# Identity matmuls on TensorE in the waits at the start and at the stage changes of a three-layer language-model tower

## The chip, the cores and the metric

One Trainium2 chip runs the program on all 8 of its cores at once, without any exchange between them. Each core has TensorE (PE, matmuls and transposes), VectorE (DVE), ScalarE (ACT), GpSimd (POOL) and SyncE (SP, which here only issues DMAs). The metric is the device time of one execution, in microseconds, which is that of the slowest core. Before the change it is 488.74 us (median of 3 runs, 487.93 to 489.35).

## The reference

Four sequences of 512 token ids go through three layers; the width is 512 throughout.

```
h = token_layer(ids)              # one-hot + sinusoid positions, then 4 single-head causal attentions
h = h + attention(layernorm(h))   # 16 query heads and 2 key heads of 32, rotary, biases, output projection
h = h + block(layernorm(h))       # rmsnorm, 16 query / 4 key heads of 128, rotary, output projection,
                                  # then 8 experts of width 256, the best 2 of each token, all 8 computed
```

Everything is float32. The result is (4, 512, 512).

## The kernel before

Two cores share a sequence. Both compute the token layer and the first attention for all 512 rows (four tiles of 128); from the third layer on each core owns two tiles of rows ("slots"). Precision is kept by splitting each float32 operand into a high and a low part of type fp32r, so that `product` (lines 66 to 72) is three matmuls (low times high, high times low, high times high). Transposes are TensorE passes against the identity `ident` and take plain float32, and so does the matmul of the first attention's probabilities with its values (L624).

The program has five stages, one after the other, each a block with one instruction stream for each engine:

- `token_stage`: software-pipelined slots over 16 units (4 layers of 4 tiles). TensorE starts when `ident`, `mask` and `share` have arrived (L192). Late in it, the first tile of the next stage is already projected.
- `attention_stage`: 64 units (4 tiles of 16 heads), with projection, rotation, the transposes of the probabilities and the output projection `out(j, g)` of a tile (three matmuls of 512 columns for each of 4 groups) set into the slots by a table of steps. DVE splits the third layer's weights meanwhile, POOL makes their low parts.
- `block_project`: normalises the rows, transposes them and projects queries, keys and values; the order stands in the list `steps`.
- `block_attend`: 32 units, one for each head and slot, and the output projection, whose weights are loaded and split here.
- `experts`: gates, up- and down-projections of 8 experts, weights loaded into 5 places, split by ACT, DVE and POOL.

Between two stages every engine drains: each reports to POOL when its last instruction has completed, POOL waits for all of them and then lets all go on. So whichever engine is last sets the beginning of the next stage, and with it the issue of that stage's DMAs (for instance `ln1` in `block_project`, the second expert's weights in `experts`). Within a stage, engines wait for each other by semaphores, and TensorE runs its stream strictly in the written order.

In `attention_stage` the last tile's output projection waits for `o_lo` (POOL), after `apply`, the matmul with the values. In `block_project` TensorE's first work is the transposes of `XN` (L1023, wait for `normed`), then the queries; its last are the transposes of the keys ("k", L1038), with waits for the rotated rows. In `block_attend` TensorE begins with `score` and ends with `out`. In `experts` it begins with the transposes of `XN` (L1541) and then waits for `x_lo`.

Of the kernel before, what the change touches and what calls it, by code (L numbers as in the profile page):

```python
# [23 lines left out]
P = 128  # L24
# [49 lines left out]

def token_stage(nc, H, const, eps, eps_ok, load_const, weights, moments, first, tok_w, ids_dram, pos_dram, iota_dram):
# [18 lines left out]
    with nc.cleanup_on_exit(), ExitStack() as ctx:  # L94
# [25 lines left out]
        w_in, w_hi, w_lo = [m.sem(f"w_in{i}") for i in range(2)], m.sem("w_hi"), [m.sem("w_lo_first"), m.sem("w_lo")]  # L120
        ids_ok, enc, enc_hi, enc_lo = m.sem("ids_ok"), m.sem("enc"), m.sem("enc_hi"), m.sem("enc_lo")
# [38 lines left out]
        def _(pool):  # L160
# [9 lines left out]

            for j in range(QT):
                lower(j + 1, 0, j)
# [14 lines left out]
        def _(pe):  # L187
            pe.wait_ge(const_ready, 48)
# [94 lines left out]
            slots(slot)  # L283

# [119 lines left out]
def attention_stage(nc, H, const, eps, eps_ok, weights, moments, moments_out, first, blk):  # L404
# [38 lines left out]
    with ExitStack() as ctx:  # L443
# [126 lines left out]
        def _(pe):  # L570
# [64 lines left out]
            def out(j, g):  # L635
                if g == 0:
                    pe.wait_ge(o_lo, j + 1)
                    free(y_uses, ("out", j))
                mm = product(pe, Y_bank[:], (O_h[:, g], O_l[:, g]), (Wo_h[:, g], Wo_l[:, g]), g == 0, g == GROUPS - 1)
                if g == GROUPS - 1:  # L640
                    mm.then_inc(wo_done, 1)
# [14 lines left out]
            slots(slot, project)  # L656

# [227 lines left out]
def block_project(nc, H, const, eps, moments, blk, own, ln1_dram, norm_dram, cos_dram, sin_dram, cosq_dram, sinq_dram, share, masks):  # L885
# [12 lines left out]
    with ExitStack() as ctx:  # L898
# [71 lines left out]

        @block.sync
        def _(sp):
            sp.dma_start(ln1[:], ln1_dram.partition_broadcast(P)).then_inc(ln1_in, 16)
            sp.dma_start(norm[:], norm_dram.partition_broadcast(P)).then_inc(tabs_in, 16)
            for t, dram, dram_q in ((cos, cos_dram, cosq_dram), (sin, sin_dram, sinq_dram)):
                sp.dma_start(t[:, 0:SLOTS], dram_q.rearrange("(j p) d -> p j d", p=P)).then_inc(tabs_in, 16)
                sp.dma_start(t[:, SLOTS:], dram.rearrange("(j p) d -> p j d", p=P)).then_inc(tabs_in, 16)
            masks.load(sp)
# [17 lines left out]
        def _(pe):  # L996
# [20 lines left out]

            for what, n, i in steps:
# [11 lines left out]
                if what == "kv":  # L1030
                    pe.wait_ge(x_lo, x_done_at("x", SLOTS + n, 0))
                    projection(bank(what, n, 0), SLOTS + n, blk.KEYS).then_inc(k_done, 1)
                    projection(bank(what, n, 1), SLOTS + n, blk.VALUES).then_inc(v_done, 1)
                if what in ("q", "k"):
# [5 lines left out]

        def bank_of(what, n, c):
            return banks[uses.index((what, n, c)) % BANKS]
# [173 lines left out]
def block_attend(nc, const, eps, own, ew, wo_dram, masks):  # L1216
# [17 lines left out]
    with ExitStack() as ctx:  # L1234
# [53 lines left out]
        def _(pe):  # L1288
# [44 lines left out]
            slots(slot)  # L1333

# [148 lines left out]
def experts(nc, const, own, ew, out):  # L1483
# [8 lines left out]
    with ExitStack() as ctx:  # L1492
# [44 lines left out]
        def _(pe):  # L1537
            for t in range(T):
# [35 lines left out]

            pe.wait_ge(x_lo, T)
# [216 lines left out]
```

## Time and profile before

| | us |
|---|---|
| median of 3 runs (lowest to highest) | 488.74 (487.93 to 489.35) |
| the profiled execution, its own time | 489.27 |
| its span, the slowest core (core 5) | 487.2 |
| spans of the 8 cores | 482.2 to 487.2 |
| PE busy on core 5 | 388.0 (80%) |
| DVE, ACT, POOL busy | 294.6, 238.0, 165.4 |

The span runs from the first to the last instruction of a core; the execution's own time is 2.07 us longer. "PEclk" is the clock that the chip granted to TensorE, as a share of the full 2.4 GHz; it stands at 1.00 or at 0.50 (1.2 GHz), and a value between them is a mean over a stretch that holds both. The column shows 1.00 too ahead of the first clock record, so in the first 20 us or so the clock has to be read from the durations of the matmuls. The ends of matmuls are modelled: of two in a row, the distance of their starts tells what one costs.

### The profile page before, as it was taken

The page shows a single profiled execution, that of the slowest core. Times are in us where ns is not written, and L with a number is a line of the kernel's source. Part 1 is how long each engine was busy: PE and PEld are TensorE (multiplying, and loading weights), DVE is VectorE, ACT ScalarE, POOL GpSimd, SP SyncE. Part 2 cuts the span into 40 slices and gives each one's busy share as a digit, 9 for nine tenths or more (in the row PEclk, how much of TensorE's full clock was granted, in tenths as well). Part 3 has the DMA queues.
Part 4 walks back from the last instruction along what each step waited for, and adds up shares of the span by engine and source line. Part 5 has one row for each costly group of instructions (what it writes and reads, how often), then busy time and mean ns, then how long its engine had stood idle before and what let it go on. Part 6 is the DMA issues. An engine that isn't in the chain of part 4 may idle for free. (4 is left out here: it accounts for less than half of the span.)

```text
span 487.2 us, 7380 instructions; the slowest of 8 cores (482.2 to 487.2 us)
## 1 busy us (share of the span) xinstructions
PE 388.0 (80%) x2496; PEld 327.4 (67%) x2496; DVE 294.6 (60%) x688; ACT 238.0 (49%) x547; POOL 165.4 (34%) x108
## 2 busy tenths in 40 slices
PE   0699999757587877785299997768799959989995
PEld 0688988646474655564178785557588749979994
DVE  2455665743748688574565686698977635952333
ACT  2377775324565666755023444777455432553430
POOL 0255663001344333243002231195400000777850
PEclk9999999997578999999669999789999987889999
DMA  8900000009600000000420000590000009774001
GB/s 215 302 23 1 1 1 0 1 5 297 218 1 1 2 1 0 3 1 1 105 89 0 2 2 0 158 326 17 1 1 1 1 8 281 254 230 134 3 0 43
DMA packets 25060, 33.29 MB, mean 68 GB/s; under 512 B 4672, under 2 KB 15168, under 8 KB 24896
## 3 DMA queue, kind: packets, MB, share of 16 engines
q1 hardware_dynamic: 25024, 32.83, 21.7%
q8 instruction: 20, 0.33, 0.3%
q14 instruction: 16, 0.13, 0.1%
HBM read 32.30 MB, written 0.52 MB: 67 GB/s over the span
## 5 line engine op out<-in xcount | busy, mean ns | idle before, releaser
L693 ACT ACTIVATE at_Pr<-at_Pr,at_least 128x128 f32<-128x128 f32 (+3 forms) x64 | 36.0, 563 | 31.5 <-DVE at_least L755 31.0
L755 DVE CUSTOM_DVE_ANT_0 at_Pr<-at_S_bank,all_mask 128x128 f32<-128x128 f32 (+3 forms) x64 | 31.0, 487 | 30.0 <-PE at_S_bank L607 29.4
L1473 POOL TENSOR_TENSOR ew_Wd_l<-ew_Wd_in,ew_Wd_h 128x1024 fp32r<-128x1024 f32 x8 | 19.9, 2483 | 69.5 <-ACT ew_Wd_h L1463 69.5
L882 POOL TENSOR_TENSOR bw_W_l<-bw_W_in,bw_W_h 128x1024 fp32r<-128x1024 f32 x12 | 28.5, 2373 | 42.3 <-DVE bw_W_h L878 42.3
L1468 POOL TENSOR_TENSOR ew_W_l<-ew_W_in,ew_W_h 128x2048 fp32r<-128x2048 f32 x7 | 32.3, 4616 | 15.2 <-ACT ew_W_h L1458 15.2
L165 POOL TENSOR_TENSOR tok_E_l<-all_H,tok_E_h 128x512 fp32r<-128x512 f32 x16 | 21.3, 1333 | 45.3 <-ACT tok_E_h L325 24.6
L1342 ACT ACTIVATE ba_Pr<-ba_Pr,ba_least 128x256 f32<-128x256 f32 (+1 forms) x32 | 19.8, 618 | 26.2 <-DVE ba_least L1378 26.1
L613 PE MATMUL at_T_bank<-all_ident,at_Pr 128*128 128x128 f32 x160 | 29.5, 285 | 1.1 <-DVE at_PT L761 0.6
L1384 DVE TENSOR_SCALAR ba_Pr<-ba_Pr,ba_rden 128x256 f32<-128x256 f32 (+1 forms) x32 | 29.0, 908 | 0.0
L70 PE MATMUL bp_bank<-bw_W_h,bp_XT_l 128*128 128x512 f32 x64 | 26.8, 419 | 0.6 <-DVE bp_XT_l L1143 0.6
L1300 PE MATMUL ba_T_bank<-all_ident,ba_Pr 128*128 128x128 f32 x96 | 17.0, 287 | 12.8 <-DVE ba_PT_l L1388 12.4
L72 PE MATMUL bp_bank<-bw_W_h,bp_XT_h 128*128 128x512 f32 x64 | 26.0, 406 | 0.0
L607 PE MATMUL at_S_bank<-at_K_s,at_Q_s 128*128 128x128 f32 (+3 forms) x64 | 25.2, 404 | 0.9 <-DVE at_least L755 0.8
L71 PE MATMUL bp_bank<-bw_W_l,bp_XT_h 128*128 128x512 f32 x64 | 25.9, 405 | 0.0
L1300 PEld LDWEIGHTS ba_T_bank<-all_ident,ba_Pr 128*128 128x128 f32 x96 | 11.1, 144 | 19.7 <-DVE ba_Pr L1384 15.2
L992 POOL TENSOR_TENSOR bp_rs<-bp_q_raw,bp_sin 128x128 f32<-128x128 f32 x16 | 8.5, 559 | 45.4 <-DVE bp_q_raw L1171 43.3
L1282 POOL TENSOR_TENSOR bw_W_l<-bw_W_in,bw_W_h 128x1024 fp32r<-128x1024 f32 x8 | 19.0, 2410 | 13.5 <-ACT bw_W_h L1356 13.5
L70 PE MATMUL ft_Q_bank<-tok_W_h,tok_ET_l 128*128 128x256 f32 x64 | 20.7, 323 | 3.6 <-issue 2.6
L613 PEld LDWEIGHTS at_T_bank<-all_ident,at_Pr 128*128 128x128 f32 x160 | 20.4, 143 | 4.4 <-issue 1.5
L70 PE MATMUL ex_G_bank<-ex_X_h,ew_W_l 128*128 128x256 f32 x64 | 20.6, 322 | 3.2 <-POOL ew_W_l L1468 1.8
L598 PE MATMUL at_X_bank<-all_ident,at_stack 128*128 128x128 f32 x72 | 12.3, 291 | 13.1 <-ACT at_Q_s L678 4.9
L1595 ACT CAST ex_A_h<-ex_hidden 128x512 fp32r<-128x512 f32 x8 | 5.0, 619 | 36.3 <-PE ex_Y_bank L72 25.9
(269 smaller groups left out, 1364.4 us busy)
## 6 DMA issues: line engine op xcount, KB each, us to landing
bw_W_in<-in_blk_w SPq DMA_DIRECT2D x6, 1024.0 KB, 15.1
bw_W_in<-in_blk_wo SPq DMA_DIRECT2D x8, 512.0 KB, 9.7
ew_W_in<-in_wg SPq DMA_DIRECT2D x8, 512.0 KB, 6.8
ew_W_in<-in_wu SPq DMA_DIRECT2D x8, 512.0 KB, 8.3
ew_Wd_in<-in_wd SPq DMA_DIRECT2D x8, 512.0 KB, 8.9
tok_W_in<-in_tok_w SPq DMA_DIRECT2D x1, 1536.0 KB, 14.1
aw_W_in<-in_attn_w SPq DMA_DIRECT2D x1, 1280.0 KB, 16.9
bp_norm<-in_blk_norm SPq DMA_DIRECT2D x1, 1280.0 KB, 7.6
```

The lines of the kernel that those rows point to most:

```text
L70: pe.matmul(out, a_l, b_h, start=start, stop=False)
L71: pe.matmul(out, a_h, b_l, start=False, stop=False)
L72: return pe.matmul(out, a_h, b_h, start=False, stop=stop)
L165: pool.tensor_tensor(E_l[level % 2][:, j], H[:, j], E_h[level % 2][:, j].bitcast(F32), ALU.subtract).then_inc(enc_lo, 1)
L607: pe.matmul(S_bank[w % 2][:, 0:n], Q_s[:, w % RING], K_s[:, h // G, 0:n], start=True, stop=True).then_inc(s_done, 1)
L613: mm = pe.transpose(T_bank[w % 2][:, bass.ts(k, P)], Pr[w % NP][:, bass.ts(k, P)], ident[:])
L693: act.activation(Pr[s % NP][:, 0:n], Pr[s % NP][:, 0:n], ACT.Exp, bias=least[:, one], scale=-1.0, accum_out=den[:, j % 2, h:h + 1])\
L755: dve.tensor_tensor_reduce(out=Pr[s % NP][:, 0:n], in0=S_bank[s % 2][:, 0:n], in1=mask[:, SEQ - n:SEQ], scale=-SCALE, scalar=-MASKED, op0= ...
L882: pool.tensor_tensor(self.piece(self.W_l, i), self.piece(self.W_in, i), self.piece(self.W_h, i).bitcast(F32), ALU.subtract).then_inc(self. ...
L1300: mm = pe.transpose(T_bank[w % 2][:, bass.ts(k, P)], Pr[w % NP][:, bass.ts(k, P)], ident[:])
L1384: dve.tensor_scalar(Pr[w % NP][:, 0:n], Pr[w % NP][:, 0:n], rden[:, one], None, ALU.mult).then_inc(p_norm, 1)
L1468: engine.tensor_tensor(lo[:], raw[:], hi[:].bitcast(F32), ALU.subtract).then_inc(self.lo, 1)
```

## The change

`keep_awake(pe, bank, left, right, count)` issues `count` float32 matmuls of 128 x 128 by 128 x 512 into a PSUM bank that nobody reads afterwards. It is called:

- in `token_stage`, before the wait for the constants, six times on `Pr[0]`, which POOL first sets to zero (a new memset and the semaphore `zeroed`); and three times after the last slot, identity times the mask;
- in `attention_stage`, three times between the last `apply` and the last tile's output projection (ahead of the wait for `o_lo`), and twice after the last slot;
- in `block_project`, six times at the beginning, once and twice ahead of the third and fourth transposes of keys, once at the end;
- in `block_attend`, three times after the last slot;
- in `experts`, once at the beginning and once after the transposes.

`bank_of` is moved up so that TensorE's stream can use it.

```diff
+def keep_awake(pe, bank, left, right, count):
+    for _ in range(count):
+        mm = pe.matmul(bank[:, 0:512], left, right, start=True, stop=True)
+    return mm
...
+        zeroed = m.sem("zeroed")
...
+            pool.memset(Pr[0][:], 0.0).then_inc(zeroed, 1)
             for j in range(QT):
                 lower(j + 1, 0, j)
...
+            pe.wait_ge(zeroed, 1)
+            keep_awake(pe, S_bank, Pr[0][:, 0:P], Pr[0][:], 6)
             pe.wait_ge(const_ready, 48)
...
             slots(slot)
+            pe.wait_ge(pt_lo, U)
+            keep_awake(pe, T_bank, ident[:], mask[:], 3)
...
             def out(j, g):
+                if g == 0 and j == QT - 1:
+                    pe.wait_ge(s_masked, U)
+                    keep_awake(pe, S_bank[0], ident[:], mask[:], 3)
                 if g == 0:
                     pe.wait_ge(o_lo, j + 1)
...
             slots(slot, project)
+            keep_awake(pe, S_bank[1], ident[:], mask[:], 2)
...
+            keep_awake(pe, banks[BANKS - 1], ident[:], H[:, 0], 6)
             for what, n, i in steps:
...
+                if what == "k" and n >= 2:
+                    pe.wait_ge(k_left, 2)
+                    keep_awake(pe, bank_of("kv", 1, 0), ident[:], H[:, 0], n - 1)
                 if what in ("q", "k"):
...
+            keep_awake(pe, bank_of("kv", 1, 0), ident[:], H[:, 0], 1)
...
             slots(slot)
+            pe.wait_ge(s_masked, U)
+            keep_awake(pe, S_bank[0], ident[:], masks.tables[SLOTS - 1][:], 3)
...
+            keep_awake(pe, G_bank[0], ident[:], own.H[:, 0], 1)
             for t in range(T):
                 pe.wait_ge(normed, t + 1)
...
+            keep_awake(pe, G_bank[0], ident[:], own.X[:, 0], 1)
             pe.wait_ge(x_lo, T)
```

## Rows read from the trace of the kernel before

**Rows 1.** The page, part 2: PE busy and granted clock in 40 slices of 12.2 us.
```profile
PE   0699999757587877785299997768799959989995
...
PEclk9999999997578999999669999789999987889999
```

**Rows 2.** Core 5 by stretches: busy PE, PEld, DVE, ACT, POOL, clock, DMA share, GB/s.
```profile
110.20:115.00 4.80, 4.80 (x14) 4.09 (x15) 2.50 (x3) 1.25 (x2) 0.85 (x2) 0.50 0.92 280
...
231.10:234.40 3.30, 3.30 (x9) 2.21 (x7) 0.00 (x0) 0.00 (x0) 0.00 (x0) 0.50 0.00 0
...
246.00:251.50 5.50, 5.50 (x13) 4.39 (x14) 4.88 (x15) 0.30 (x1) 0.00 (x0) 0.50 0.18 62
299.70:306.10 6.40, 1.93 (x14) 1.24 (x12) 4.05 (x7) 2.47 (x5) 0.87 (x2) 1.00 0.00 0
306.10:313.00 6.90, 5.54 (x22) 4.81 (x22) 4.08 (x18) 4.51 (x13) 0.00 (x0) 0.51 0.43 129
395.20:399.60 4.40, 0.00 (x0) 0.00 (x0) 1.63 (x4) 2.30 (x4) 0.00 (x0) 0.85 0.00 0
403.00:408.40 5.40, 5.40 (x25) 5.40 (x26) 1.15 (x2) 0.53 (x1) 0.00 (x0) 0.50 0.98 292
```

**Rows 3.** Timeline of the first 27 us: start, duration, engine, line, operation.
```profile
10.45 1.11 PE L194 MATMUL tok_X_bank<-all_ident,all_H 128*128 128x128 f32 x4 [10.45 <-DMA all_share<-in_share]
...
21.85 0.41 PE L72 MATMUL ft_Q_bank<-tok_W_h,tok_ET_h 128*128 128x256 f32 x1
...
25.07 0.28 PE L72 MATMUL ft_Q_bank<-tok_W_h,tok_ET_h 128*128 128x256 f32 x1
```

**Rows 4.** Timeline around the end of the token stage.
```profile
105.66 0.30 ACT L801 ACTIVATE mt_std<-mt_mv,all_eps 128x4 f32<-128x4 f32 x1 [4.64 <-DVE mt_mv L795]
106.86 0.18 DVE L711 RECIPROCAL at_rstd<-mt_std 128x4 f32<-128x4 f32 x1 [1.24 <-PEq L94]
...
115.55 0.41 PE L598 MATMUL at_X_bank<-all_ident,at_stack 128*128 128x128 f32 x2
```

**Rows 5.** Timeline, the last tile's output projection and what stands before it.
```profile
222.90 1.09 PE L613 MATMUL at_T_bank<-all_ident,at_Pr 128*128 128x128 f32 x8
...
226.03 1.08 PE L624 MATMUL at_O_bank<-at_PT,at_V 128*32 128x128 f32 x32
...
229.97 0.50 PE L70 MATMUL ft_Y_bank<-aw_Wo_h,at_XT_l 128*128 128x512 f32 x1 [2.87 <-POOL at_XT_l L564]
230.31 0.40 PE L71 MATMUL ft_Y_bank<-aw_Wo_l,at_XT_h 128*128 128x512 f32 x1
230.54 0.40 PE L72 MATMUL ft_Y_bank<-aw_Wo_h,at_XT_h 128*128 128x512 f32 x1
...
231.82 0.63 PE L70 MATMUL ft_Y_bank<-aw_Wo_h,at_XT_l 128*128 128x512 f32 x1
232.25 0.63 PE L71 MATMUL ft_Y_bank<-aw_Wo_l,at_XT_h 128*128 128x512 f32 x1
```

**Rows 6.** Timeline from there into the projection stage.
```profile
234.63 0.69 DVE L776 TENSOR_TENSOR all_H<-ft_Y_bank,all_H 128x512 f32<-128x512 f32 x1 [6.76 <-PE ft_Y_bank L72]
...
236.30 0.30 ACT L801 ACTIVATE ma_std<-ma_mv,all_eps 128x4 f32<-128x4 f32 x1 [6.48 <-DVE ma_mv L795]
...
242.58 1.42 DVE L1136 SCALAR_TENSOR_TENSOR bp_XN<-or_H,bp_few,bp_ln 128x512 f32<-128x512 f32 x2 [1.81 <-DMA bp_ln<-in_ln]
243.39 1.97 PE L1023 MATMUL bp_X_bank<-all_ident,bp_XN 128*128 128x128 f32 x8 [8.80 <-DVE bp_XN L1136]
```

**Rows 7.** Timeline, end of the projection stage and first unit of the attention.
```profile
306.30 0.69 DVE L1143 TENSOR_TENSOR ow_K_l<-bp_X_bank,ow_K_h 128x512 fp32r<-128x512 f32 x1 [1.37 <-ACT ow_K_h L1065]
...
308.42 0.42 DVE L1378 CUSTOM_DVE_ANT_0 ba_Pr<-ba_S_bank,sm_mask 128x256 f32<-128x256 f32 x1 [1.43 <-PE ba_S_bank L72]
```

**Rows 8.** The chain of waits at the beginning of the experts: start, duration, what.
```profile
399.54 9.48 DMA ew_Wd_in<-in_wd
```

**Rows 9.** Timeline, the same place on TensorE.
```profile
399.63 1.97 PE L1541 MATMUL ex_Y_bank<-all_ident,ex_XN 128*128 128x128 f32 x8 [4.47 <-DVE ex_XN L1612]
```

More of the change, by code:

```diff
@@ L969, in place_of, with bank_of @@
             return n if what == "q_rope" else SLOTS + n
+        def bank_of(what, n, c):
+            return banks[uses.index((what, n, c)) % BANKS]
         @block.sync
@@ L1039, in _ @@
                     mm.then_inc(x_done, 1)
-        def bank_of(what, n, c):
-            return banks[uses.index((what, n, c)) % BANKS]
+            keep_awake(pe, bank_of("kv", 1, 0), ident[:], H[:, 0], 1)
         def destination(what, n, i, part):
```

## The prediction

> **What bounds the kernel now.** I read the granted clock along the page first, then busy times by stretches where it dips, then the timeline around each dip, and the chain of waits last.
>
> The page shows the full clock for most of the span, with dips around slices 9 to 12, 19 and 20, 25 to 27 and 33 to 36 [rows 1]. Most lie at a change of stage. The pattern is the same each time: TensorE waits for an elementwise chain, the clock falls to its lower level (1.2 GHz), and the first dense matmuls of the next stage run at half speed. Stretches of TensorE work wholly at half clock on core 5, the slowest: 110.2 to 115.0, 231.1 to 234.4, 246.0 to 251.5, 306.1 to 313.0 (0.51) and 403.0 to 408.4 [rows 2]. At the start the clock column says nothing, but a matmul of 256 columns takes 0.41 us at 21.85 and 0.28 at 25.07 [rows 3], so the first 23 us or so are at half clock too. What half clock costs is in the starts of 512-column matmuls: 0.23 us apart at 230.3, 0.43 apart at 231.8 [rows 5], so 0.20 us for each.
>
> The change can win only where such a stretch lies on the path. It can lose where the added matmuls outlast the wait they are put into, since every stage change waits for the last engine to drain.
>
> **The price of one added matmul.** The trace has no float32 matmul of 512 columns over the full array. L624 is float32, and the 16 matmuls of `apply` appear as 32 records [rows 5], so a filler is two records. Lower end: each runs as the fp32r ones, 2 x 0.23 = 0.46 us. Upper end: eight float32 transposes of 128 columns fill 1.09 us [rows 5], some 0.12 us apart without the last one's tail, twice what a quarter of the 0.23 would be; at this rate 512 columns cost 0.47 us, two records 0.94. The transposes are the nearest rows in type and width, so I take 0.9 us at full clock and 1.8 at half, and keep 0.46 and 0.94 as ends. The Trainium skill (FP8 and Floating Point Precision, on emulating FP32) has true float32 go through the array in four passes; by that figure a filler would be an estimated 4 x 512 / 2.4 GHz = 0.85 us, and the sum below would hardly move.
>
> **The parts, in order of time (core 5; its execution took 489.27 us for a span of 487.2).**
>
> *Start, six fillers.* They begin once POOL's memset is done, about 1.3 us in. Six at half clock would be 10.8 us, to 12.1; if the clock rises after the first few, they end by 8 to 10 us. The first transposes run at 10.45 [rows 3]. Between the fillers and the first dense matmuls at 14.2 us lie again some 5 us with only four transposes. An idle stretch of 3.1 us was enough to lose the clock before 398.3 (0.85 over 395.2 to 399.6) [rows 2], so I expect it lost again before it is of use. Gain 0. Cost 0: the weights' low part and the second tile's encoding occupy DVE until about 13.4 us, which covers a start of the transposes up to 1.2 us late. Bounds: 0.5 us lost; 3 gained, if the clock held through 14 to 24 us (some 27 matmuls of 256 columns at 0.1 us each).
>
> *End of the token stage, three fillers.* TensorE's last matmul starts at 103.50, so the fillers run from 103.7 to 106.4 and drain at about 106.5. Before, ACT was last: its square root ends at 105.96 and DVE starts the next stage at 106.86 [rows 4], 0.9 us later. Now TensorE is last, and the barrier comes 0.5 us later. What follows is a DVE, ACT and POOL chain up to the first stacked transposes at 115.55 [rows 4], and all of it moves by 0.5. The half clock from 110.2 to 115.0 [rows 2] may shrink, but the projection done in it is for the second tile and ends when that chain ends; a faster one then waits. Cost 0.5 us, bounds 0 (price 0.46) to 0.7, or 0.5 gained if the projection does hold the chain.
>
> *Last output projection, three fillers.* `apply` starts at 226.03 and takes until 226.9 [rows 5]; three fillers end at 229.6, and POOL's `XT_l` lets TensorE go at 229.97 after 2.87 us of idling [rows 5]. They fit by 0.3 us. The projection is 12 matmuls, of which 8 ran slow: 8 x 0.2 = 1.6 us. DVE's addition at 234.63 waits for the last of them, statistics and square root follow directly to 236.6 [rows 6], so the whole 1.6 is on the path. Bounds 0.8 to 1.8. The two fillers after it (1.8 us, from 232.8) end by 234.7, ahead of ACT at 235.0: hidden.
>
> *Projection stage, six fillers.* They run from the barrier, now about 235.3, to 240.7. `XN` came at 242.58 behind the load of `ln1` [rows 6], which is issued at the barrier and so moves with it, to 241.0. Cover: 1.0 us, as the first transposes come at 241.8. Then come eight transposes and from about 244.2 the dense queries. The two gaps left are 1.1 and 1.5 us. From 299.7 to 306.1 core 5 had nothing but transposes (1.93 busy of 6.4 us) and kept 1.00 [rows 2]; that is emptier than what I expect here, so the clock holds. Gain: 246.0 to 251.3 at half clock is 12.5 matmuls x 0.2 = 2.5 us, and 0.2 on the transposes. TensorE's busy digits are 9 in each slice from 244 to 292 [rows 1], so it passes on. Other cores rise sooner before and have less to gain, and on some the clock may still fall in these gaps. I take 2.1, bounds 0 to 2.7.
>
> A rule speaks against the last step. The Trainium skill (TensorE: Matmul & The Clock Gate, Part 4, PE-mode transpose) says that transposes do not count as busy in the way matmuls do. By it the gap would be 3.5 us long and the clock would be lost again; the row of 299.7 disagrees. What it would give is the second rival below.
>
> *Tail of the projection stage, 1 + 2 + 1 fillers.* They stand around the last transposes, where 299.7 to 306.1 leaves TensorE 4.5 us of idling [rows 2] and DVE is busy until 307.0 [rows 7]; 3.6 us of fillers fit, and the last one ends about 306.4. Cost 0. With them there is no long gap and the half clock of 306.1 to 313.0 [rows 2] goes. It is worth little: DVE waits 1.43 us for the first scores [rows 7], of which 0.3 goes, and the next units are a chain over three engines; from 314 us POOL and DVE, splitting weights, set the pace. I take 0.6, bounds 0 to 1.5.
>
> *End of the block's attention, three; experts, one and one.* TensorE idles 395.2 to 399.6 [rows 2]; 2.7 us end at 397.7 and one more fits from the barrier, 398.5, to 399.4, before the transposes at 399.63 [rows 9]. Cost 0, bound 0.2. The first gate and up projections then run at full clock instead of half (403.0 to 408.4 [rows 2]) and end some 3 us sooner. Nobody needs them: the chain goes from the barrier over the load of the second expert, 9.48 us to 409.0 [rows 8], to DVE's split of it and on, and DVE turns to the first expert's product only after that split. Gain 0, bound 0.5.
>
> **Sum.** +0.5 - 1.6 - 2.1 - 0.6 = -3.8 us. The profiled execution would take 489.27 - 3.8 = 485.5; the median lay 0.5 below it, so the forecast is **484.9 us**.
>
> **Rivals.**
>
> *Faster, but the projection stage loses the clock again (20%).* The fillers stop at 240.7 and two gaps follow. Then 244.2 to about 248 runs at half clock, which gives 1.0 there instead of 2.1, and 0.2 less in the tail: -0.5 + 1.6 + 1.0 + 0.4 = 2.5 gained, 486.2 us. For it: some of eight cores will be unlucky in time, and the slowest counts. Against it: the row of 299.7.
>
> *The fillers are short (5%).* At 0.46 us the six cover only 235.3 to 238.1 and the clock is lost; the token stage's cost is gone as well: 1.6 + 0.6 gained, 486.5 us. For it: the narrow float32 rows of L624, 1.08 us for 32 records [rows 5]. Against it: the transposes.
>
> *The gain is absorbed, or the fillers do not hold the clock (8%).* The stages after 314 and 399 us are set by POOL, DVE and loads, which start at barriers; if the barriers moved but the loads landed no sooner, most would go. Only -0.5 + 0.5 is left, 488.7 us.
>
> *Slower (7%).* The fillers run at half clock. The point from which it decides is the clock at the six of the projection stage. If it is low at the barrier, because the three before the output projection did not hold it, the six begin at 236.9, need 1.8 us each until the clock rises, and end at 245 to 247.5 instead of ahead of the transposes at 243.4 [rows 6]: 1.5 to 4 us late. With the 0.5 of the token stage that is 2 to 4 slower, less some 1 for the clock then being up: 490.7 us. For it: at the start just this happens, harmlessly. Against it: the clock is full until 231, and the fillers before the output projection end before that.
>
> **How the numbers follow.** The forecast has 60%, with a range of its own of 483.2 to 486.8. Three runs of this kernel spread over 1.4 us, so a difference under 0.3% (1.5 us) can't be told from none: faster means below 487.3, slower above 490.2. Faster: 60 + 17 of the first rival + 4 of the second = 81%. Same: the rest of those and the absorbed case, and 2 of the slower one = 13%. Slower: 6%. For 8 in 10 the range takes the forecast's own with the bounds of the projection stage and of the tail below, and the first two rivals above: 483.0 to 487.6.
>
> **What would show it.** On the slowest core: fillers with starts 0.9 us apart at full clock; clock 1.00 and 0.23 us apart at the last output projection, DVE's addition 1.6 us after the token stage's shift; TensorE the last to drain before the first barrier, and that barrier half a microsecond later; clock 1.00 through the first queries; 307 to 313 at full clock; the gate projection done sooner and the second expert's split no sooner after its barrier; the start as before up to 14 us, still 0.41 us for 256 columns until about 20. It is wrong if the fillers are much longer than 0.94 us, since all covers but the one of 1.0 us are smaller than that.

## The result

| | before | after |
|---|---|---|
| median of 6 runs (lowest to highest), us | 489.05 (487.82 to 490.05) | 485.69 (484.65 to 487.19) |
| the profiled execution, its own time | 489.27 | 485.44 |
| its span, slowest core | 487.2 (core 5) | 483.6 (core 2) |
| spans of the 8 cores | 482.2 to 487.2 | 475.3 to 483.6 |

The ratio is 0.9939, with a 95% interval of 0.9918 to 0.9961: 3.0 us faster (1.9 to 4.0). Forecast were 484.9 us and a range of 483.0 to 487.6. In some executions the cores of one die run at a lower clock and the time is longer; these are left out of the medians and ratios given here.

The page of the kernel after, its slowest core; below the span's line stand the same two rows as in [rows 1]:

```profile
span 483.6 us, 7497 instructions; the slowest of 8 cores (475.3 to 483.6 us)
...
PE   6799999786587878687979999678799998989995
...
PEclk9599999998569998999999999978899999899999
```

Of the dips of [rows 1] the one at slices 19 and 20 is gone. The one around slices 9 to 11 stands, as deep as before, and this core still has one at 26 to 28, inside the block's attention (core 5, the slowest before, has a smaller one, as the next rows show). The 5 in slice 1 is no new loss: the clock's records begin with the first fillers now, and show the half clock of the first 20 us that had to be read from durations before [rows 3].

The kernel after, core 5 by stretches (columns as in [rows 2]):

```profile
112.10:115.50 3.40, 3.40 (x12) 2.83 (x12) 1.93 (x3) 1.25 (x2) 0.02 (x1) 0.50 0.75 216
122.30:142.80 20.50, 12.98 (x64) 10.18 (x63) 12.13 (x43) 10.26 (x39) 6.25 (x4) 0.50 0.39 138
...
231.10:236.00 4.90, 4.80 (x17) 2.93 (x16) 0.48 (x1) 1.19 (x1) 1.27 (x1) 1.00 0.00 0
...
246.00:251.50 5.50, 4.67 (x21) 3.86 (x21) 4.95 (x13) 0.90 (x3) 0.00 (x0) 1.00 0.54 154
...
305.50:312.00 6.50, 4.75 (x32) 3.93 (x33) 5.03 (x26) 5.77 (x15) 0.00 (x0) 1.00 0.66 197
316.90:320.30 3.40, 2.92 (x11) 2.76 (x12) 3.22 (x8) 2.96 (x8) 3.40 (x2) 0.50 0.98 302
...
401.00:408.40 7.40, 7.40 (x66) 7.40 (x65) 4.57 (x4) 1.69 (x3) 0.00 (x0) 1.00 1.00 280
```

Four of the five slow stretches of [rows 2] are at full clock now: last output projection, first queries, start of the block's attention, first expert. The second row is a stretch that the prediction never spoke of, 20.5 us at half clock early in the attention stage; its counterpart before was shorter:

```profile
121.80:138.90 17.10, 10.08 (x51) 7.69 (x51) 10.76 (x34) 8.34 (x33) 6.26 (x4) 0.50 0.44 155
```

The next table is worked out from the instants at which the engines leave the barriers between stages, on all eight cores of each profiled execution. It rests on one execution of each kernel and gives medians over the cores, in us; "token ends" is the instant of the first barrier, the others are lengths, and medians don't add up to the span. The rows below the first two are the experiments.

| kernel | token ends | attention | projection | block attention | experts | span |
|---|---|---|---|---|---|---|
| before | 106.0 | 130.1 | 69.0 | 91.5 | 86.8 | 483.4 |
| after | 105.9 | 130.1 | 67.4 | 89.1 | 86.5 | 479.9 |
| no_start | 106.2 | 129.7 | 67.2 | 89.2 | 86.2 | 478.9 |
| start_held | 104.1 | 130.1 | 66.5 | 90.1 | 86.8 | 478.5 |
| no_token_end | 105.2 | 129.8 | 67.3 | 90.1 | 86.9 | 480.3 |
| later_only | 105.5 | 128.9 | 67.0 | 90.1 | 86.3 | 478.8 |
| no_out | 105.8 | 130.4 | 67.3 | 91.7 | 86.5 | 482.0 |
| no_six | 106.1 | 130.1 | 70.1 | 90.1 | 86.3 | 483.8 |
| no_tail | 107.1 | 130.1 | 67.4 | 90.8 | 87.1 | 481.6 |
| no_experts | 105.8 | 130.1 | 66.6 | 90.2 | 86.6 | 479.2 |
| turns_only | 106.8 | 129.2 | 66.6 | 91.4 | 85.9 | 480.3 |
| attention_held | 105.7 | 127.6 | 66.7 | 90.3 | 85.7 | 478.1 |
| all_held | 104.4 | 127.7 | 66.9 | 88.2 | 87.0 | 474.8 |
| all_held_early | 103.5 | 128.1 | 67.1 | 88.0 | 85.8 | 472.8 |

The gain came from the projection stage (1.6) and the block's attention (2.4). The attention stage, in which 1.6 were forecast, has not moved. The end of the token stage stays at 106 although the fillers there cost 0.5 (below): in both kernels four of the eight cores leave that stage late, at 106.6 to 107.5, and four at 104.6 to 105.3, so this median lies between two groups and says little.

### The profile page after: what moved, and what is told of

The parts are those of the page before. It is cut to its first block and busy times, and to the rows that moved or that the text cites. A ratio compares the mean times of both kernels' runs of the same rounds, so it can differ in the third digit from the quotient of the medians.

```text
span 483.6 us, 7497 instructions; the slowest of 8 cores (475.3 to 483.6 us)
## 1 busy us (share of the span) xinstructions
PE 410.2 (85%) x2554; PEld 333.2 (69%) x2554; DVE 292.7 (61%) x688; ACT 238.3 (49%) x547; POOL 166.0 (34%) x109
## 5 line engine op out<-in xcount | busy, mean ns | idle before, releaser
L772 DVE CUSTOM_DVE_ANT_0 at_Pr<-at_S_bank,all_mask 128x128 f32<-128x128 f32 (+3 forms) x64 | 31.1, 488 | 30.9 <-PE at_S_bank L620 30.3
L1492 POOL TENSOR_TENSOR ew_W_l<-ew_W_in,ew_W_h 128x2048 fp32r<-128x2048 f32 x7 | 32.3, 4620 | 14.8 <-ACT ew_W_h L1482 14.8
L1408 DVE TENSOR_SCALAR ba_Pr<-ba_Pr,ba_rden 128x256 f32<-128x256 f32 (+1 forms) x32 | 26.6, 830 | 0.0
L70 PE MATMUL bp_bank<-bw_W_h,bp_XT_l 128*128 128x512 f32 x64 | 25.6, 400 | 0.8 <-DVE bp_XT_l L1165 0.8
L72 PE MATMUL bp_bank<-bw_W_h,bp_XT_h 128*128 128x512 f32 x64 | 25.0, 391 | 0.0
L1322 PEld LDWEIGHTS ba_T_bank<-all_ident,ba_Pr 128*128 128x128 f32 x96 | 11.4, 147 | 18.6 <-DVE ba_Pr L1408 13.1
L70 PE MATMUL ex_G_bank<-ex_X_h,ew_W_l 128*128 128x256 f32 x64 | 19.2, 299 | 4.0 <-POOL ew_W_l L1492 2.6
```

Source lines behind the costliest of these rows:

```text
L70: pe.matmul(out, a_l, b_h, start=start, stop=False)
L72: return pe.matmul(out, a_h, b_h, start=False, stop=stop)
L772: dve.tensor_tensor_reduce(out=Pr[s % NP][:, 0:n], in0=S_bank[s % 2][:, 0:n], in1=mask[:, SEQ - n:SEQ], scale=-SCALE, scalar=-MASKED, op0= ...
L1322: mm = pe.transpose(T_bank[w % 2][:, bass.ts(k, P)], Pr[w % NP][:, bass.ts(k, P)], ident[:])
L1408: dve.tensor_scalar(Pr[w % NP][:, 0:n], Pr[w % NP][:, 0:n], rden[:, one], None, ALU.mult).then_inc(p_norm, 1)
L1492: engine.tensor_tensor(lo[:], raw[:], hi[:].bitcast(F32), ALU.subtract).then_inc(self.lo, 1)
```

## The experiments

"Filler" is one call's multiplication, 128 by 128 by 512 in float32. The kernels of each group of experiments ran on one chip, so each is given as a ratio to the kernel before on the same chip (its medians there were 488.8 to 490.4 us). The ratio of the kernel after is 0.9939. The intervals reach 0.003 to 0.005 to either side, so of all the kernels below only all_held and all_held_early lie clear of it; what a single set is worth is read from the length of its stage. The stages that an experiment leaves untouched show how much such a median varies by itself: the block's attention has medians of 89.1 to 91.7 us in the nine kernels that keep the fillers ahead of it and have none inside it.

### The start: no_start and start_held

no_start takes the six fillers and their memset out:

```diff
-            pool.memset(Pr[0][:], 0.0).then_inc(zeroed, 1)
...
-            pe.wait_ge(zeroed, 1)
-            keep_awake(pe, S_bank, Pr[0][:, 0:P], Pr[0][:], 6)
```

> The changed kernel without the six fillers at the start and without their memset. Theory (they bring nothing): first barrier 104.5 to 107.5 us by core, total within 1 us of the changed kernel, 485 to 486.5. Rival (they spare some cores the half clock until 23 us): all cores near 107, total 1 to 2 us longer.

start_held keeps them and adds three between the first transposes and the first projection:

```diff
             def slot(s):
+                if s == PROJECT:
+                    keep_awake(pe, S_bank, ident[:], mask[:], 3)
                 if 0 <= s - PROJECT < U:
                     project(s - PROJECT)
```

> The changed kernel with three more fillers, between the first transposes and the first projection of the token stage. Theory (in the changed kernel the six fillers at the start raise the clock, but 4 to 5 us of near idling follow and it is lost again at 12 to 14 us, so the slowest cores run at half clock until 22 to 23 us): all eight cores keep full clock from about 6 us through the token stage; first barrier at 101 to 103 us on every core instead of 105.0 to 107.5; the total 3 to 5 us below the changed kernel, about 481.5. Rival (the early part is set by loads and by the DVE and ACT chain, so the clock there does not matter): first barrier within 0.5 us of before, total 485.7 as the changed kernel.

no_start: 486.97 us, ratio 0.9944 (0.9913 to 0.9975); the token stage ends at 106.2 instead of 105.9, so the six bring nothing that shows. start_held: 484.76 us, ratio 0.9896 (0.9855 to 0.9936); the token stage ends at 104.1, 1.8 us sooner, on six cores at 103.6 to 104.2. That is less than the theory's 101 to 103; cores 0 and 7 still lost the clock at 11 us, for 3.4 us, and leave at 105.3 and 105.7. The timeline of TensorE tells why the three help, first of the kernel after, then of start_held, both on core 2:

```profile
10.13 0.65 PE L205 MATMUL tok_X_bank<-all_ident,all_H 128*128 128x128 f32 x4 [1.53 <-DMA all_share<-in_share]
13.62 0.55 PE L70 MATMUL ft_Q_bank<-tok_W_h,tok_ET_l 128*128 128x256 f32 x1 [2.84 <-issue]
13.97 0.42 PE L71 MATMUL ft_Q_bank<-tok_W_l,tok_ET_h 128*128 128x256 f32 x1
14.19 0.41 PE L72 MATMUL ft_Q_bank<-tok_W_h,tok_ET_h 128*128 128x256 f32 x1
```

```profile
10.78 2.74 PE L78 MATMUL tok_S_bank<-all_mask,all_ident 128*128 128x512 f32 x6
14.07 0.36 PE L70 MATMUL ft_Q_bank<-tok_W_h,tok_ET_l 128*128 128x256 f32 x1 [0.54 <-issue]
14.26 0.28 PE L71 MATMUL ft_Q_bank<-tok_W_l,tok_ET_h 128*128 128x256 f32 x1
14.38 0.28 PE L72 MATMUL ft_Q_bank<-tok_W_h,tok_ET_h 128*128 128x256 f32 x1
```

In the idle 2.84 us the clock is lost, and the projections step by 0.21 us instead of 0.12. On this core the three fillers set the first projection back by 0.45 us, and the token stage ends 2.6 us sooner (104.0 instead of 106.6).

### The end of the token stage: no_token_end and later_only

```diff
             slots(slot)
-            pe.wait_ge(pt_lo, U)
-            keep_awake(pe, T_bank, ident[:], mask[:], 3)
```

> The changed kernel without the three fillers at the end of the token stage. Theory: TensorE is then not the last to drain, the first barrier is 0.5 us sooner; and the attention stage, in which the half clock ended 34.5 to 35.3 us after the barrier instead of 31.9 to 32.8 before the change, has it end near 32 again and takes 128.5 us instead of 130.1; total 1.5 to 2 us below the changed kernel, about 484. Rival (only the barrier): attention stage 130.1 us, total 0.5 below. Second rival (those fillers do good by shortening the half clock at the head of the attention stage): total longer.

486.10 us, ratio 0.9915 (0.988 to 0.9951), and the token stage ends 0.7 us sooner. The attention stage, expected at 128.5, has a median of 129.8, because it fell into two kinds: 128.6 to 129.4 us on cores 0, 2, 3 and 4, where the long half-clock stretch ends 32.3 to 33.2 us after the barrier, and 130.2 to 130.5 on the others, where it ends at 35.1 to 35.4 and another stretch follows at 76 to 80. In the kernel after all eight cores are of the second kind (34.5 to 35.3), in the kernel before seven of eight have the early places (32.1 to 32.8, and nothing between 50 and 124 us; core 2 ends its long stretch at 31.9 but falls again at 76 and 97). With both early sets in place the first kind is rare elsewhere too: on one core of eight in no_six, no_tail and no_out, on two in no_experts, on three in start_held.

later_only leaves both early sets out, start and token end.

> The changed kernel without the six multiplications at the start and without the three at the end of the token stage; all from the attention stage's output projection on stay. Theory (where the half-clock stretches of the attention stage fall depends on what TensorE does just around its barrier, and the two sets before it moved them to the dearer places on all eight cores): the long half-clock stretch ends 31.9 to 32.8 us after the barrier on most cores, as in the kernel before, the last score comes at 114.3 to 114.8 instead of 116.0, the stage takes 128.4 to 128.9 us; total 484 to 485.2 us, 0.5 to 1.5 below the changed kernel, of which 0.5 is the token stage's earlier barrier. Rival (the places are scattered from execution to execution, and the kernel before happened to have them early): stretch ends at 34.5 to 35.4 on half of the cores or more, stage median 129.5 us or more, total 485.2 to 486 us.

486.04 us, ratio 0.9906 (0.9867 to 0.9945). Six of eight cores are of the first kind (ends at 32.3 to 33.2), the stage's median is 128.9: the theory's kind of stage, on fewer cores than before the change. On these six the stage takes 128.6 to 129.4 us, against 130.0 to 130.3 on the cores of the kernel before with the same places of the falls: here the fillers at the last output projection do shorten the stage, by some 1.4 us. By the ratio the total stands 4.6 us below its own kernel before; the interval overlaps that of the kernel after, so that the totals don't tell the two apart, and the stage lengths do. The next lines show DVE's operation on the scores, once for each of the 64 units, on core 7 in the kernels before, after and later_only (after the count shortest, median and longest in ns, then the first and the last start in us; L755, L772 and L766 are the same operation):

```profile
L755 DVE CUSTOM_DVE_ANT_0 at_Pr<-at_S_bank,all_mask x64: 280/486/693, 119.3 to 221.5; 128x128 f32<-128x128 f32 x16, 128x256 f32<-128x256 f32 x16, 128x384 f32<-128x384 f32 x16, 128x512 f32<-128x512 f32 x16
```

```profile
L772 DVE CUSTOM_DVE_ANT_0 at_Pr<-at_S_bank,all_mask x64: 278/485/692, 119.7 to 223.3; 128x128 f32<-128x128 f32 x16, 128x256 f32<-128x256 f32 x16, 128x384 f32<-128x384 f32 x16, 128x512 f32<-128x512 f32 x16
```

```profile
L766 DVE CUSTOM_DVE_ANT_0 at_Pr<-at_S_bank,all_mask x64: 280/484/692, 117.6 to 219.8; 128x128 f32<-128x128 f32 x16, 128x256 f32<-128x256 f32 x16, 128x384 f32<-128x384 f32 x16, 128x512 f32<-128x512 f32 x16
```

The 64 units take 102.2 us, 103.6 us and 102.2 us from the first to the last.

### The attention stage itself: no_out and attention_held

no_out leaves out the three ahead of the last output projection:

```diff
-                if g == 0 and j == QT - 1:
-                    pe.wait_ge(s_masked, U)
-                    keep_awake(pe, S_bank[0], ident[:], mask[:], 3)
```

> Without the three multiplications ahead of the last output projection; all others stay. Theory (the three keep the granted clock at 1.00 for the 32 matmuls of L624, but what they give is partly given back earlier in the same stage by where the clock's falls land): the stretch from the last score to the end of the attention stage is 15.6 us long again instead of 14.1, the 32 output matmuls take 1.0 to 1.1 us in two halves at a granted clock of .50, and the attention stage is 131.5 us where the long half-clock stretch ends about 35 us after its barrier and 130.1 where it ends by 33; total 1.0 to 1.8 us above the changed kernel. Rival (the whole gain of this place is eaten in the stage, so that it is worth nothing by itself): the attention stage stays at 130.1 and the total within 0.5 us of the changed kernel.

486.96 us, ratio 0.9949 (0.9912 to 0.9986). The stage's median is 130.4 and the total 0.5 us above the kernel after by the ratio, nearer to the rival than to the theory, but not by the way that either gives. From the last score to the barrier five cores take 14.1 us without these fillers, only core 0 15.5, cores 2 and 3 16.6. Their output projection, core 2 and then core 5 of no_out:

```profile
231.80:237.50 5.70, 4.84 (x11) 3.80 (x12) 0.00 (x0) 0.70 (x1) 0.81 (x1) 0.50 0.00 0
```

```profile
226.00:235.00 9.00, 6.04 (x51) 3.78 (x49) 2.26 (x4) 2.58 (x4) 1.26 (x1) 1.00 0.00 0
```

So the clock is not always lost in this gap. It was in seven of eight cores of the kernel before, and they had lost it nowhere between 50 and 124 us after the barrier. In no_out the cores that lost it at 76 or 87 us kept it here, save cores 2 and 3, which lost it at both places (132.6 and 132.5 us). With the fillers in place no core of any of the other twelve kernels loses the clock here. The late kind of stage has a fall elsewhere in its stead, and so the kernels before and after both end at 130.1. The sum shows it too: seven cores of the kernel before spent 30.7 us of this stage at half clock (core 2 spent 37.6), and so did all eight of the kernel after.

attention_held adds six fillers in the stage's first 25 us:

```diff
+                if step == "turn" and j == 2:
+                    pe.wait_ge(biased, 3 * j)
+                    keep_awake(pe, Q_bank, ident[:], mask[:], 3)
                 if step == "turn":
...
+                if step == "stack" and j == 0 and i >= 2:
+                    keep_awake(pe, O_bank, ident[:], mask[:], 1)
                 if step == "stack":
```

> The changed kernel plus six more multiplications within the attention stage: one ahead of each of the last three sets of stack transposes of the first tile (L611, where TensorE idled 0.5 to 1.5 us each) and three ahead of the transposes of the third tile (L596, where it idled 4.1 us). Theory (the attention stage lost in its first 35 us what the output projection gained, to a half-clock stretch of 20 us that these idle times bring): the half-clock stretch of 14.5 to 35 us after the barrier goes or is cut to under 10 us, the last score comes 1 to 3 us earlier than 116.0 us after the barrier, the stage takes 127 to 129.5 us and the total is 1 to 3 us below the changed kernel. Rival 1 (the scores wait for the vector engine there, whatever the clock): stretch gone, but stage 129.5 to 130.5 us and total unchanged. Rival 2 (the multiplications stand in the way of the transposes and scores, at 0.86 to 1.7 us each): stage 131 to 133 us, total 1 to 3 us above.

484.42 us, ratio 0.9899 (0.9853 to 0.9945), and the theory's stage: 127.4 to 127.7 us on seven cores. On core 0 both kernels leave the barrier at 105.0; the same stretch of the kernel after, then of attention_held:

```profile
119.00:139.50 20.50, 13.19 (x66) 10.53 (x67) 11.76 (x41) 9.52 (x38) 6.26 (x4) 0.50 0.36 122
```

```profile
119.00:139.50 20.50, 15.33 (x95) 10.42 (x95) 13.21 (x47) 11.23 (x44) 6.47 (x5) 0.92 0.32 106
```

66 matmuls at half clock have become 95, the fillers' eight records among them, with 3.4 of the 20.5 us left at half clock. The scores there did not set the pace by themselves (rival 1), and the fillers did not stand in the way (rival 2).

### The projection stage: no_six and no_tail

```diff
-            keep_awake(pe, banks[BANKS - 1], ident[:], H[:, 0], 6)
             for what, n, i in steps:
```

> The changed kernel without the six fillers at the beginning of the projection stage. Theory: half clock again for the first 1 to 5 us of its dense matmuls, the stage 1 to 3 us longer than the 66.0 to 68.0 us of the changed kernel, total 1.5 to 2.5 us longer, about 487.5. Rival (the shorter stage comes from the fillers ahead of it, which leave the clock up): no difference.

488.35 us, ratio 0.9962 (0.9932 to 0.9992). The stage takes 70.1 us instead of 67.4, so the six are worth 2.7 here; the ratio, less precise, gives 1.1 us. Core 5 of no_six, ahead of and in the first queries:

```profile
239.90:250.10 10.20, 6.68 (x19) 5.38 (x20) 6.57 (x17) 1.47 (x3) 0.00 (x0) 0.50 0.70 218
```

no_tail leaves out the 1 + 2 + 1 at the stage's end:

```diff
-                if what == "k" and n >= 2:
-                    pe.wait_ge(k_left, 2)
-                    keep_awake(pe, bank_of("kv", 1, 0), ident[:], H[:, 0], n - 1)
...
-            keep_awake(pe, bank_of("kv", 1, 0), ident[:], H[:, 0], 1)
```

> Without the 1 + 2 + 1 multiplications at the end of the block projection stage; the six at its start stay. Theory (they hold the clock over the stage's end, so that the block-attention stage begins at full clock): the projection stage's own length stays at 67.4 us within 0.5, the half-clock stretch in the first 7 us of the block-attention stage is back as in [rows 2], and that stage takes 90.5 to 91.5 us at the median core instead of 89.1; total 1.0 to 2.5 us above the changed kernel. Rival 1 (as priced in the prediction): total 0.3 to 0.8 us above. Rival 2 (the block-attention stage's shorter time comes from the six fillers having moved the phase of the clock's falls, not from these): stage 89 to 90 us, total within 0.4 us of the changed kernel.

487.27 us, ratio 0.9949 (0.9923 to 0.9974). The stage stays at 67.4, the block's attention takes 90.8 instead of 89.1. Core 5 of no_tail:

```profile
299.20:303.10 3.90, 1.05 (x8) 0.60 (x6) 2.98 (x5) 1.82 (x4) 0.86 (x2) 1.00 0.00 0
303.10:313.40 10.30, 7.17 (x29) 5.97 (x29) 5.82 (x25) 5.59 (x15) 0.00 (x0) 0.50 0.37 102
```

After 3.9 us with 1.05 us of TensorE's work the clock is lost for 10.3 us. That is the first theory's stretch, and it is back on all eight cores. What it costs is less than the 1.7 us between the two medians, for in this stage the clock falls again later, and where it does decides more. The total is 0.5 us above the kernel after by the ratio, and the median over all 72 cores of the nine kernels that keep these fillers is 90.1 us, 0.7 below no_tail. Cores with the same later falls can be compared. First core 4 of no_tail (stage 89.7 us), then core 7 of the kernel after (89.3 us), each at the stage's beginning and at its two later falls:

```profile
305.00:310.50 5.50, 5.26 (x22) 4.72 (x22) 3.11 (x17) 4.07 (x11) 0.00 (x0) 0.50 0.73 268
317.30:320.70 3.40, 3.11 (x12) 2.85 (x13) 3.02 (x8) 2.32 (x6) 3.40 (x2) 0.50 0.93 309
341.20:344.60 3.40, 3.40 (x13) 2.75 (x12) 2.95 (x9) 1.59 (x4) 1.14 (x1) 0.50 0.00 0
```

```profile
305.10:310.60 5.50, 4.00 (x27) 3.31 (x27) 4.12 (x22) 4.70 (x13) 0.00 (x0) 1.00 0.56 160
316.60:320.00 3.40, 2.72 (x11) 2.56 (x12) 3.32 (x9) 2.29 (x6) 3.40 (x3) 0.50 0.89 317
340.50:343.90 3.40, 3.40 (x12) 2.71 (x11) 2.62 (x7) 1.08 (x3) 1.52 (x1) 0.50 0.00 0
```

Cores with just these two later falls take 88.6 to 89.9 us (28 cores, median 89.0) where the beginning is at full clock and 89.7 or 89.8 (two cores each of no_tail and of the kernel before) where it is at half: some 0.7 us. Where the first of the two is about 7 us long instead of 3.4, the stage takes 89.5 to 92.6 us (16 cores, median 90.8) with the beginning at full clock and 91.7 to 92.2 (8 cores, median 91.8) at half. So the fillers are worth 0.5 to 1.0 us by these three ways of looking, near rival 1, and for the rest of what lies between the kernels before and after rival 2 is not excluded.

### Do transposes hold the clock: turns_only

```diff
-        mm = pe.matmul(bank[:, 0:512], left, right, start=True, stop=True)
+        for _ in range(7):
+            mm = pe.transpose(bank[:, 0:P], right[:, 0:P], left)
     return mm
```

The fillers at the start are left out too.

> No multiplications at the program's start; everywhere else each 128 by 512 multiplication of the identity is replaced by seven 128 by 128 transposes of the same table against the identity, 0.117 us each at full clock by the rows of transposes, so 0.82 us instead of 0.86. Theory (transposes hold the granted clock just as other matmuls do, as core 5 kept 1.00 over 299.7:306.1 with little but transposes in [rows 2]): projection stage 67 to 68 us, last output projection at full clock, total 485.5 to 487.5 us, as without the start's multiplications. Rival (the Trainium skill, TensorE: Matmul & The Clock Gate, Part 4: transposes do not count as busy time for the clock): the clock falls at each of these places as in the kernel before; projection stage 69 to 70 us, block attention 91 us, total 488 to 490 us.

486.36 us, ratio 0.9937 (0.991 to 0.9964). The filling transposes of the projection stage (42 in 4.78 us), and the stretch behind them, on core 5:

```profile
233.60 4.78 PE L79 MATMUL bp_bank<-all_ident,all_H 128*128 128x128 f32 x42 [0.79 <-PEq L453]
```

```profile
233.40:246.00 12.60, 11.15 (x72) 9.64 (x73) 10.26 (x26) 1.47 (x3) 0.00 (x0) 1.00 0.60 189
```

On five of eight cores the stage takes 66.0 to 66.8 us, as with the matmuls; on three (70.2 to 70.6) the clock was lost at 242 to 245 us, after the fillers. Falls behind the six occur with matmuls as fillers too, on 8 of 88 cores in the eleven kernels that have them (attention_held's cores 2 and 3: 69.6 and 70.1 us), so more seldom; whether three of eight is chance or a weaker hold is open. no_six shows 69.1 to 70.5 on every core. So the full clock during and behind the transposes on five cores, and the median of 66.6, decide against the rival. The block's attention, 91.4 us, begins at full clock, and five of its cores have three later falls or a long one (90.7 to 92.4 us). The Trainium skill (TensorE: Matmul & The Clock Gate, Part 4, PE-mode transpose) says of transposes in transpose mode that they do not count as busy for the clock in the same way; the float32 transposes of this kernel, which the trace records as matmuls, did hold it.

### The experts, and everything together: no_experts, all_held, all_held_early

no_experts leaves out the 3 + 1 + 1.

> Without the 3 + 1 + 1 multiplications at the end of the block-attention stage and in the expert stage. Theory (the prediction's: this stage's begin waits for its weights' transfer, so the clock there buys nothing): block-attention and expert stages within 0.5 us of the changed kernel at the median core, total 485 to 487 us. Rival (they keep the clock over the stage's first projections): expert stage 0.5 to 1.5 us longer, total 486.5 to 488 us.

487.0 us, ratio 0.9952 (0.9923 to 0.998), expert stage 86.6 against 86.5: the theory's, though all eight cores spend 7 to 10 us of its first 11 at half clock again. The block's attention, 90.2, lies outside the expected 0.5 of 89.1 and inside the 89.1 to 91.7 of the kernels with the same code there.

all_held is start_held and attention_held in one, with fillers in two more stages:

```diff
             def turn(w):
+                if w in (4, 5, 9, 14):
+                    keep_awake(pe, Y_bank[SLOTS - 1], ident[:], masks.tables[SLOTS - 1][:], 1 + (w in (5, 14)))
                 pe.wait_ge(p_norm, w + 1)
...
+                if e == E - 1:
+                    keep_awake(pe, G_bank[E % 2], ident[:], own.X[:, 0], 2)
                 pe.wait_ge(ew.down_lo, e + 1)
```

> The changed kernel with more multiplications, at the places where the trace still shows TensorE idle ahead of a fall of its clock: three ahead of the token stage's first projection (as start_held), the six of attention_held, six within the block-attention stage (one ahead of the transposes of its 5th and 10th score, two ahead of those of the 6th and 15th, L1327, where it idled 0.7 to 3.7 us), and two ahead of the last expert's down projection (L70 into Y_bank, 2.24 us idle, after which its last eight matmuls took 0.43 us instead of 0.23). Theory (each stage is priced by itself): token stage 104.1, attention 127.6, projection 66.7, block attention 87.5 to 89.5 instead of 89.1 to 90.3, experts 1.0 to 1.6 us below 86.5; total 479 to 482.5 us. Rival (what is gained in one stage moves the phase of the clock in the next and comes back there): single stages as said, but the sum of the stages and the total 483 to 485 us, no better than attention_held.

> all_held without the three multiplications at the token stage's end. Theory (they hold the barrier back by 0.53 us and buy nothing): token stage 103.6 us, attention stage 127.6 us within 0.3, total 0.3 to 0.7 us below all_held. Rival (what they buy is the clock over the attention stage's first 9 us): attention stage 0.5 to 2 us longer, total at or above all_held.

all_held: 479.44 us, ratio 0.981 (0.9777 to 0.9844). all_held_early: 479.0 us, ratio 0.9798 (0.9766 to 0.9829), so 9.9 us (8.4 to 11.4) below the kernel before. The two can't be told apart by their totals; the token stage ends 0.9 us sooner in the second, and its attention stage is 0.4 longer, so whether those three fillers buy anything stays open. The block's attention takes 88.0 to 88.2 us, as expected, and varies over the cores by 0.8 and 1.3 us instead of 4.7: of the sixteen cores fifteen keep the clock through the whole stage. The last expert did not give its 1.0 to 1.6: 87.0 and 85.8 against 86.5. The gain of each stage did not come back in the next, so the rival is out. The page of all_held_early:

```profile
span 475.7 us, 7553 instructions; the slowest of 8 cores (469.9 to 475.7 us)
...
PE   7899999758696877787989999779899998899996
...
PEclk9999999988988999799999999999999999999999
```

## Why the prediction was right, and where its steps missed

The total was met in part by luck, through two misses of opposite sign: the attention stage gave nothing where 1.6 us were forecast, and the block's attention 2.4 where 0.6 were.

- *Price of a filler (0.9 us).* Right. The timeline of the kernel after, core 5, at the end of the token stage and around the last output projection:

```profile
103.94 2.74 PE L78 MATMUL tok_T_bank<-all_mask,all_ident 128*128 128x512 f32 x6
...
105.87 0.30 ACT L818 ACTIVATE mt_std<-mt_mv,all_eps 128x4 f32<-128x4 f32 x1 [4.64 <-DVE mt_mv L812]
...
107.60 0.18 DVE L728 RECIPROCAL at_rstd<-mt_std 128x4 f32<-128x4 f32 x1 [1.76 <-PEq L101]
...
229.51 2.84 PE L78 MATMUL at_S_bank<-all_mask,all_ident 128*128 128x512 f32 x6
...
232.46 0.50 PE L70 MATMUL ft_Y_bank<-aw_Wo_h,at_XT_l 128*128 128x512 f32 x1
...
235.52 0.69 DVE L793 TENSOR_TENSOR all_H<-ft_Y_bank,all_H 128x512 f32<-128x512 f32 x1 [5.18 <-PE ft_Y_bank L72]
...
237.80 5.39 PE L78 MATMUL bp_bank<-all_H,all_ident 128*128 128x512 f32 x12 [0.60 <-PEq L456]
```

  Twelve records fill 5.39 us, six 2.74, so three fillers more cost 2.65: 0.88 each.
- *Start (0).* Right: clock lost between the fillers and the projections. Of the 3 us that the bound names, about 1.8 were to be had, by fillers at another place (start_held).
- *Token end (+0.5).* Right for the barrier. From the end of ACT's square root to DVE's next instruction 1.43 us pass (107.60 - 106.17), against 0.90 in [rows 4]: 0.53 us. What these fillers and those at the start do to the places of the later falls had no term.
- *Last output projection (-1.6, "so the whole 1.6 is on the path").* The size at the place is right: from its first matmul to DVE's addition 3.06 us, against 4.66 in [rows 5, 6]. The step failed in taking the rest of the stage as unchanged. The last score came some 1.6 us later after the barrier than before (116.0 or 116.1 on all cores, against 114.3 to 114.8 on seven of eight), with the half-clock stretches at other places, and the stage stayed at 130.1. In later_only, on the six cores that keep the early places, some 1.4 of the forecast 1.6 us are left. The prediction compared only the stretches that the diff touches; 121.8 to 138.9, the longest of all in the kernel before, had no row and no term.
- *Projection, six (-2.1, bounds 0 to 2.7).* The mechanism was right: full clock over 246.0 to 251.5, where [rows 2] had 0.50. Worth 2.7 by no_six, 1.6 between the medians of before and after; on the cores that were slow here before, cores 0, 5 and 7, it was 3.7, 2.6 and 3.5. The row that the step leans on, 299.7 to 306.1 in [rows 2], is weaker than it was taken to be: the clock held through it and was lost at its end, at 306.1. turns_only bears the step out better.
- *Tail (-0.6, bounds 0 to 1.5).* The price holds as far as the runs can tell: 0.5 us by no_tail's ratio, 0.7 to 1.0 by cores with the same later falls. The step that failed is the one that left the rest of the stage as it was. The stage became 2.4 us shorter at the median core, and its length follows the later falls: in the kernel after five cores have two short ones (88.7 to 89.3 us), one has none (87.8) and two have long ones or three (90.7 and 92.5), where four of the kernel before have a long one (91.7 to 91.9). That is not a steady gain of these fillers, as no_out shows (91.7 us with all of them in place): as far as the runs show, the 1.8 us beyond the forecast are luck.
- *Block attention's end and experts (0).* Right: 86.8 and 86.5. The load still sets the stage's beginning. In the chain of waits of the kernel after, core 5, it is issued 1.1 us behind the barrier as before, takes 7.51 us against 9.48 in [rows 8], and a DVE split follows. The shorter load is not the fillers' doing as far as shown: no_experts, without them, has the same stage length.

```profile
395.57 7.51 DMA ew_Wd_in<-in_wd
403.11 1.24 DVE ew_W_h L1503
```

- *The rivals.* The slower one did not occur: the clock was full at the six. The first one, clock lost again behind them, occurs on single cores of the experiments (three of turns_only, three of no_token_end, two of attention_held, one each of three others); after the change the projection stage took 66.0 to 68.0 us on all eight. The prediction calls this rival the second where it cites the rule on transposes; in its list it stands first. And its chances add up otherwise by its own terms: 14% the same and 5% slower, not 13 and 6.

What stays open: why the falls in the attention stage take the early or the late places, and why those in the block's attention come or stay away. Taking both early sets of fillers out brought six of eight cores back to the early kind, taking one of them out three or four, and leaving both in gave none to three, so these sets seem to have a part in it, by one execution of each kernel. It is not one of the two alone, and I can't tell a core's kind from its rows before the fall.

## What to carry to other kernels

List every stretch at half clock, on several cores, before any filler is placed, the long ones inside a stage first: six fillers into the idle times ahead of one 20 us stretch brought 2.5 us, where nine at the program's start and at the first change of stage brought none. A filler belongs directly ahead of the dense work it is to speed up, with its whole length inside an idle time; one that is the last to drain before a barrier costs what it sticks out. And a stage's gain is checked by the stage's length: a gain at its end can be eaten by a fall of the clock at its beginning. Before a stage's median is credited to a set of fillers, look how much it varies between kernels that do not differ there: here by up to 2.6 us.

## What the runs showed of the hardware

- The granted clock was 1.00 or 0.50 in every record of these traces; 0.92 or 0.51 over a stretch is a mean of the two. How often and how long it falls differs from core to core: the attention stage with its code as in the kernel after took from 128.5 us (core 4 of no_start) to 134.8 (core 0 of start_held, at half clock from 110.4 to 141.1).
- A core's mean granted clock rose from 0.925 to 0.929 before to 0.939 to 0.956 after and 0.968 to 0.978 in all_held_early. The cores of the kernel after, three of eight (span, mean clock):

```profile
core 0: 475.3 us, clock 0.956
...
core 2: 483.6 us, clock 0.939
...
core 6: 475.7 us, clock 0.956
```

  The slowest core is the one with the lowest clock, 8.3 us behind the fastest. Before, the clocks were alike and the spans 5.0 us apart. So an uneven gain was part of the change: the median core gained 3.5 us (483.4 to 479.9), and the slowest, which is what is timed, 3.6.
